# Cross attention on one core: the maxima of the next head group taken in pairs at the borders of scores and weighted sums

### What is the reference?

```python
x = x + xattn(layernorm(x), ctx)       # 256 tokens, D=256; context 4096 x 256; 16 heads, 4 kv heads, head 64
    # q = x Wq.T ; k = ctx Wk.T ; v = ctx Wv.T
    # scores = q k.T / 8 ; attn = softmax(scores) ; out = attn v ; out Wo.T
x = x + diff_attn(layernorm(x))        # two causal softmaxes, their difference normalised
x = x + moe(layernorm(x))              # top 8 of 64 experts and 2 shared ones
```

### Which lines change?

Singles between the scores go from blocks 1 to 6 (blocks 0 and 7 keep theirs). The fills become pairs: after the scores one in MX and one in S[0], after the second weighted sum one in MX (every second block), after the fourth one in S[1] and one in MX. A fill in S[0] or S[1] waits for the exponentials of the tile that was there; scores in them wait for the reduction. VectorE takes the late pairs after its last addition of the block, and the two subtractions of `q_low` move behind them.

```diff
-PLANS = (((3, 4), (9, 11)), ((1, 2, 3, 4, 5, 6), (8,)), ((1, 2, 3, 4, 5, 6), (8, 10)), ((1, 2, 3, 4, 5, 6), (8,)),
-         ((1, 2, 3, 4, 5, 6), (8, 10)), ((1, 2, 3, 4, 5, 6), (8,)), ((1, 2, 3, 4, 5, 6), (8, 10)), ((1, 2, 3, 4), ()))
+EARLY, MIDDLE = ((8, 2), (8, 0)), ((10, 2),)
+LATE = ((12, 1), (12, 2))
+PLANS = (((3, 4), ((9, 2),) + LATE), ((), EARLY + LATE), ((), EARLY + MIDDLE + LATE), ((), EARLY + LATE),
+         ((), EARLY + MIDDLE + LATE), ((), EARLY + LATE), ((), EARLY + MIDDLE + LATE[:1]), ((1, 2, 3, 4), ()))
...
+def free_at(i):
+    last = {}
+    for b in range(len(PLANS)):
+        one, two = tiles_at(b)
+        for banks, first, n in [([i % 2], i, 1) for _, i in one] + [([0, 1] if home == 2 else [2 + home], i, 2) for _, i, home in two]:
+            if first == i:
+                return max(last.get(k, 0) for k in banks)
+            for k in banks:
+                last[k] = first + n
+
+def scores_free(b, home):
+    return max([i + 2 for _, i, h in tiles_at(b)[1] if h == home], default=0)
...
-                src = (MX, ACC)[i // 2 % 2] if g == 0 else MX
+                src = (MX, ACC)[i // 2 % 2] if g == 0 else (S[0], S[1], MX)[home]
...
-                    for _, i in two[:1]:
-                        reduce_pair(g + 1, i)
+                    for p, i, home in two:
+                        if p < 10:
+                            reduce_pair(g + 1, i, home)
                     if g and g + 1 < KV and 2 <= b < 6:
                         invert(g - 1, b - 2)
-                    if g + 1 < KV and b == 0:
-                        q_low(g + 1, 0)
                     if g + 1 < KV and b == 7:
                         max_row(g + 1)
+                    for p, i, home in two:
+                        if p == 10:
+                            reduce_pair(g + 1, i, home)
                     if on_vector(T + 3):
                         vector_add(T + 3)
-                    for _, i in two[1:]:
-                        reduce_pair(g + 1, i)
-                    if g + 1 < KV and b == 1:
-                        q_low(g + 1, 1)
+                    for p, i, home in two:
+                        if p == 12:
+                            reduce_pair(g + 1, i, home)
+                    if g + 1 < KV and b < 2:
+                        q_low(g + 1, b)
...
+                    if home < 2:
+                        pe.wait_ge(probs_ready, last_read + 1)
...
                     if T >= 2:
                         pe.wait_ge(probs_ready, T - 1)
+                    if g + 1 < KV and t % 4 < 2 and t >= 4 and scores_free(t // 4 - 1, t % 4):
+                        pe.wait_ge(mx_reduced, reduced(g + 1) + scores_free(t // 4 - 1, t % 4))
...
-                            fill_pair(g + 1, i)
+                            fill_pair(g + 1, i, home, g * KT + 4 * b + 2 + home)
```

More of the change, by code:

```diff
@@ L70, in tiles_at @@
     one, two = PLANS[b]
-    return [(p, first + n) for n, p in enumerate(one)], [(p, first + len(one) + 2 * n) for n, p in enumerate(two)]
+    return [(p, first + n) for n, p in enumerate(one)], [(p, first + len(one) + 2 * n, home) for n, (p, home) in enumerate(two)]
+def free_at(i):
[9 more added lines that the diff above has]
+    return max([i + 2 for _, i, h in tiles_at(b)[1] if h == home], default=0)
 assert sum(len(one) + 2 * len(two) for one, two in PLANS) == FILLS
@@ L789, in q_low, with reduce_pair @@
                 nc.vector.tensor_tensor(lo[0:HD, :, j, :], qraw[half, 2 * g:2 * g + 2, :], hi[half, :, j, :], op=ALU.subtract).then_inc(q_lo, 1)
-            def reduce_pair(g, i):
+            def reduce_pair(g, i, home=2):
                 dve.wait_ge(mx_filled, reduced(g) + i + 2)
                 c, u = divmod(i, QT)
-                src = (MX, ACC)[i // 2 % 2] if g == 0 else MX
+                src = (MX, ACC)[i // 2 % 2] if g == 0 else (S[0], S[1], MX)[home]
                 nc.vector.tensor_reduce(mpart[:, c, u:u + 2], src[:], AX.X, ALU.max).then_inc(mx_reduced, 2)
@@ L1067, in _, with fill_waits @@
                     last.then_inc(q_psum, 1)
-            def fill_waits(g, i, n):
+            def fill_waits(g, i):
                 c, u = divmod(i, QT)
-                pe.wait_ge(mx_reduced, reduced(g) + max(i + n - 2, 0))
+                pe.wait_ge(mx_reduced, reduced(g) + free_at(i))
                 if i == 0:
@@ L1093, in fill_one, with fill_pair @@
                 c, u = divmod(i, QT)
-                fill_waits(g, i, 1)
+                fill_waits(g, i)
                 mm(MX[:, i % 2, :], Q1[g % 2][:, u * P:u * P + P], K1[g % 2][:, c * CHUNK:(c + 1) * CHUNK], start=True, stop=True).then_inc(mx_filled, 1)
-            def fill_pair(g, i):
+            def fill_pair(g, i, home=2, last_read=0):
                 c, u = divmod(i, QT)
@@ L1104, in fill_pair @@
                 else:
-                    fill_waits(g, i, 2)
-                dst = (MX, ACC)[i // 2 % 2] if g == 0 else MX
+                    fill_waits(g, i)
+                    if home < 2:
+                        pe.wait_ge(probs_ready, last_read + 1)
+                dst = (MX, ACC)[i // 2 % 2] if g == 0 else (S[0], S[1], MX)[home]
                 for w, (K, rows) in enumerate(((K2, slice(0, HD)), (K1, slice(HD, P)))):
@@ L1227, in place @@
                             fill_one(g + 1, i)
-                    for p, i in two:
+                    for p, i, home in two:
                         if p == here:
-                            fill_pair(g + 1, i)
+                            fill_pair(g + 1, i, home, g * KT + 4 * b + 2 + home)
             for g in range(KV):
```

### What did one profiled run look like?

The page is one execution under the profiler, slowest core; times in us unless marked ns, Lnnn a source line. Parts: engine busy times, 40 slices in busy tenths (PEclk is TensorE's granted clock), DMA queues, the critical chain, the costliest instruction groups (busy, mean ns, idle before and its releaser), DMA issues.

```text
span 525.8 us, 7196 instructions
## 1 busy us (share of the span) xinstructions
PE 501.5 (95%) x2567; PEld 327.7 (62%) x2567; DVE 356.0 (68%) x582; ACT 289.5 (55%) x494; POOL 322.3 (61%) x213
## 2 busy tenths in 40 slices
PE   7999989999999999999999999999999686899997
PEld 5778765655654645555556555555468443699996
DVE  3488884986766887867978851542454998326785
ACT  2767744543557654557756546354647786143552
POOL 2523536777778998978999978675777230002551
PEclk8999999999999999999999999999999678999999
DMA  6222002000000000000000434000094000015200
GB/s 219 81 80 81 1 1 92 1 0 2 0 2 0 2 0 0 1 0 2 0 2 1 161 142 178 0 0 2 1 316 164 1 1 2 0 48 169 91 22 20
DMA packets 16251, 24.79 MB, mean 47 GB/s; under 512 B 1622, under 2 KB 12504, under 8 KB 15832
## 3 DMA queue, kind: packets, MB, share of 16 engines
q1 hardware_dynamic: 16216, 24.34, 13.5%
HBM read 24.01 MB, written 0.33 MB: 46 GB/s over the span
## 4 chain that ended last, share of the span: by engine, by line
PE 83%; DVE 7%; ACT 3%; POOL 3%; issue 2%; DMA 1%; SPq 0%; DVEq 0%; POOLq 0%; ACTq 0%
PE ACC L1203 22%; PE S L1192 12%; PE S L1193 11%; PE MX L1095 6%; PE ACC L1416 6%; PE S L1383 6%; PE MX L1109 4%; PE S L1132 3%; PE S L1144 3%; PE S L1065 2%; DVE mpart L797 1%; PE S L1274 1%; POOL w1l L475 1%; DMA wq_sb<-wq_dram 1%; PE MX L1336 1%
## 5 line engine op out<-in xcount | busy, mean ns | idle before, releaser
L438 POOL TENSOR_TENSOR sum_p<-sum_p,probs 128x512 f32<-128x512 f32 (+1 forms) x123 | 220.0, 1789 | 47.9 <-ACT probs L589 34.1
L589 ACT ACTIVATE probs<-S 128x1024 f32<-128x1024 f32 x128 | 129.7, 1026 | 124.2 <-PE S L1193 117.3
L1203 PE MATMUL ACC<-probs,V 128*64 128x512 f32 x512 | 120.2, 601 | 0.0
L803 DVE TENSOR_REDUCE mpart<-MX 128x1 f32<-128x512 f32 x126 | 86.8, 691 | 31.0 <-PE MX L1095 30.2
L1192 PE MATMUL S<-Q,K 128*128 128x512 f32 x256 | 106.6, 416 | 0.5 <-ACT probs L589 0.4
L1193 PE MATMUL S<-Q,K 65*128 65x512 f32 x256 | 101.2, 395 | 0.0
L797 DVE TENSOR_REDUCE mpart<-MX 128x2 f32<-128x1024 f32 x49 | 59.9, 1221 | 19.0 <-PE MX L1109 16.9
L1192 PEld LDWEIGHTS S<-Q,K 128*128 128x128 f32 x256 | 48.5, 189 | 38.6 <-issue 25.1
L1203 PEld LDWEIGHTS ACC<-probs,V 128*64 128x64 f32 x512 | 32.6, 136 | 58.6 <-issue 51.8
L849 DVE TENSOR_TENSOR ACC<-ACC,probs 128x512 f32<-128x512 f32 x65 | 45.0, 692 | 31.4 <-ACT probs L589 31.2
L480 POOL TENSOR_TENSOR w2hl<-w_sb,w2hl 128x256 fp32r<-128x256 f32 x32 | 23.5, 738 | 51.5 <-ACT w2hl L505 41.5
(11 more groups left out here) (201 smaller groups left out, 872.1 us busy)
## 6 DMA issues: line engine op xcount, KB each, us to landing
w_sb<-w_dram SPq DMA_DIRECT2D x2, 4096.0 KB, 13.7
raw<-ctxT_dram SPq DMA_DIRECT2D x8, 512.0 KB, 3.7
spread<-cw_scratch SPq DMA_DIRECT2D x32, 128.0 KB, 3.0
sw_sb<-sw_dram SPq DMA_DIRECT2D x2, 1024.0 KB, 14.2
wq_sb<-wq_dram SPq DMA_DIRECT2D x1, 1024.0 KB, 6.7
wo_sb<-wo_dram SPq DMA_DIRECT2D x1, 1024.0 KB, 4.8
awk_sb<-awk_dram SPq DMA_DIRECT2D x2, 512.0 KB, 5.2
awq_sb<-awq_dram SPq DMA_DIRECT2D x1, 512.0 KB, 3.8
```

The lines of the kernel that those rows point to most:

```text
L438: nc.gpsimd.tensor_tensor(total[:, cols], total[:, cols], probs[:, T % RING, cols], op=ALU.add).then_inc(psum_added, 1)
L589: nc.scalar.activation(probs[:, T % RING], S[T % 2].rearrange("p u q -> p (u q)"), ACT.Exp, scale=XSCALE).then_inc(probs_ready, 1)
L803: nc.vector.tensor_reduce(mpart[:, c, u:u + 1], MX[:, i % 2, :], AX.X, ALU.max).then_inc(mx_reduced, 1)
L1203: last = mm(ACC[HD * b:HD * b + HD, 0, :], V[:, t, g * HD:g * HD + HD], probs[:, T % RING, b * 512:b * 512 + 512], start=(t == 0), stop=(t ...
```

### What were the times without the change?

| | before |
|---|---|
| median of 3 runs | 531.64 us |
| profiled execution | 527.63 us, span 525.8 us |
| busy TensorE / VectorE / ScalarE / GpSimd | 501.5 / 356.0 / 289.5 / 322.3 us |
| chain that ended last | TensorE 83%, VectorE 7%, ScalarE 3%, GpSimd 3% |
| single fills (L1095) | 126, 50.1 us |
| paired fills (L1109) | 98, 24.6 us |
| reduction of a single (L803) / of a pair in MX (L797) | 691 / 1221 ns |
| exp of a tile (L589) | 128, mean 1026 ns |

### Faster or slower?

Slower: a run takes 1.1% more time than it did.

| | before | after |
|---|---|---|
| median | 528.85 us (8 runs) | 534.04 us (8 runs) |
| ratio to before | 1 | 1.0107, 95% interval 1.0069 to 1.0145 |
| span of the profiled execution | 525.8 us | 531.5 us |
| TensorE / VectorE busy | 501.5 / 356.0 us | 501.8 / 344.9 us |

The ratio is taken over all the runs and is not the quotient of the medians (1.0098). The medians are 5.2 us apart; the interval of the ratio stands for 3.6 to 7.7 us. The 25 runs of before taken with the first experiments have a median of 527.17 us, and after lies 6.9 us above that. With equal mean granted clock, 0.979, the distance is 8.0 us (533.79 us in 4 runs of after, 525.80 us in 13 of those 25). So the change costs some 5 to 8 us.

What follows compares the result with a forecast made beforehand. TensorE was taken as the bound, 95% busy and 83% of the chain. Saving 0.6 us a block, less 0.55 us of waiting, left 1 to 2 us; VectorE waits cost 3 to 3.5 us: 533.3 us, range 526 to 541.

Steps and rivals of the forecast that it cites:

- three cases: Whole kernel against before: chance of faster 0.3, of no change 0.32, of slower 0.38.
- What TensorE saves: Blocks 1 to 6: six singles removed, 1.41 us, less the added pairs and shape changes; a block shrinks by 0.6 us.
- Singles between scores hide under exponentials: Score tiles: singles fill TensorE during exponentials, so 0.55 us of the 0.6 us returns as waiting, 18 times.
- another path: Without singles the fourth score tile starts at 3.48 us, after two exponentials of 1.09 us, instead of about 2.9 us.
- The wait on S[1]: Second tile of a block waits for the S[1] pair's maximum on VectorE; some 0.1 us shows 18 times.
- The reciprocals: Groups 1 and 2: reciprocals of 0.87 us precede the middle pair, adding about 0.4 us in four blocks.
- The other side: Pairs and return to scores cost less, waits hide in one another: 0.3 us a block stays, about 526 us; faster 0.3.

Runs made afterwards that it cites:

- the first experiments: Changed kernel with S[1] reduction halved 529.70 us, exponential halved 526.21 us, q_low ahead of late pairs 532.57 us; kernel before with only the pair in S[0] 530.28 us.

### Why the prediction had the direction right and the size too small

The forecast was 533.3 us, 1.7 us above the 531.64 us of before then known, with slower the likeliest of three cases at 0.38. The time was 534.04 us, but against 528.85 us for before, now from eight runs: the slowdown was 5.2 us, not 1.7. That the absolute number came so near is luck: the earlier three runs of before lay 2.8 us above the later median.

**The main cause** is that TensorE now waits twice among the scores of each block, and the two waits together take more than the pairs save. The six singles had filled the time that ScalarE's exponentials need; without them a later score tile waits for an exponential, the third when the second is in time, the fourth when the second is late. And the change adds a wait for VectorE: a late pair is put into S[1], which the second score tile of the next block needs, and its reduction is not done in time.

- With only that reduction shortened (half of its columns, 0.69 us instead of 1.22) the kernel took 529.70 us, a ratio of 1.0031 to before instead of 1.0107, and the three groups 6.1 us less.
- With only the exponential shortened (half of its columns, 0.60 us instead of 1.03) it took 526.21 us, and the three groups 7.8 us less. In the kernel before the same edit took 1.3 us from the three groups (525.03 us in all) and left blocks 2 to 6 as long as they were.
- With both shortened it took 520.32 us, 1.3% below before.

The blocks with four pairs (3 and 5) tell the whole sum:

| | singles (before) | pairs (change) |
|---|---|---|
| as it is | 9.34 us | 9.67 us |
| S[1] reduction halved | | 9.42 us |
| exponential halved | 9.35 us | 9.24 us |
| both halved | | 8.87 us |

The difference of 0.33 us is thus 0.55 and 0.25 us of waiting less 0.48 us saved, within 0.01 us. How the waiting is shared out depends on which is taken away first: beside the shortened exponential the wait on S[1] is worth 0.37 us (9.24 less 8.87) and not 0.25, and the other 0.43 us (9.67 less 9.24) and not 0.55.

- **What TensorE saves.** Forecast: 0.6 us a block. Measured: 0.48 us (9.35 less 8.87). The six singles took 1.35 us (first to last score matmul 4.98 us with them, 3.63 us without, no wait in either), forecast 1.41. The second pair at the border after the scores cost 0.23 us, as forecast. The two pairs after the weighted sums cost 0.67 us with the changes of tile shape: from the end of the last weighted sum (four take 3.48 us) to the next score it went from 0.10 to 0.77 us. The Trainium skill, "TensorEngine Tiling (Array Packing)", section Key Properties, says that changing the tiling mode drains TensorE; the trace agrees, with a gap of some 0.1 us ahead of each change. The first distance behind a change is 0.34 us, where fills and scores otherwise follow at 0.235 us, but so it is behind a mere wait (111.16 to 111.50 in after).
- **Singles between scores hide under exponentials.** Forecast: 0.55 us of the saving comes back as waiting. Measured: 0.55 us (9.42 less 8.87). With the S[1] reduction halved the third tile started at 2.32 us, when the first exponential had ended, instead of at 1.97; the fourth at 3.37 us instead of 2.92. That is 0.45 us: 0.35 us of waiting and 0.1 us for the slower first distance behind it. The other 0.1 us stands between the last score matmul and the first weighted sum (1.10 us from start to start instead of 0.99); what holds TensorE there is not shown, only that the shorter exponential ends it. The forecast had reached the same size by another path, the fourth tile waiting for the second exponential. That happens in the changed kernel, where the second tile is late (112.43), but with the reduction shortened the second exponential had ended 0.16 us before the fourth tile. In the kernel before, halving the exponential left these blocks at 9.35 us: nothing was waiting there.
- **The wait on S[1].** This is the step that was sized worst. Forecast: 0.1 us a block, from 0.6 us between fill and reduction, 1.22 us of reduction, and 1.7 us until the tile could start. Measured: the reduction ends 1.84 us after the fill's start, and TensorE starts another 0.15 us later, at 1.99 us, so 0.29 us late. The forecast had no term for that 0.15 us. Of the 0.28 us by which a regular block came out longer than forecast (0.33 instead of 0.05), 0.15 us is this wait and 0.12 us the smaller saving. The late second tile then delays its exponential, and the fourth tile waits for that one: the 0.29 us is not absorbed by the waits that were there, and 0.25 us stays at the end of the block. Blocks 2 to 5 show it in each group, blocks 6 and 7 0.2 us of it; over the three groups the shortened reduction took away 6.1 of the 7.4 us that the change adds there, 1.85 us of that in one block that stood out (below). The 1.2 us left are 0.9 us in the twelve blocks 2 to 5 (the other wait less the saving, 0.08 us each) and 1.2 us in three longer blocks at the start of groups 1 and 2, less some 0.9 us in blocks that are shorter than before (blocks 6, and block 1 of groups 0 and 1).
- **The reciprocals.** Forecast: 0.4 us more in four blocks of groups 1 and 2. It did not come: block 4 takes 10.24 and 10.25 us in groups 1 and 2, with a reciprocal, and 10.22 us in group 0, without. In block 4 of group 1 the reduction behind the reciprocal ends at 209.20, still before the pair that comes next in MX, at 209.46.
- **The order of q_low** (a subtraction that VectorE does in blocks 0 and 1 and that the change moved behind the late pairs). It had no term. One block took 11.82 instead of 10.25 us, another 10.34 instead of 9.67 (below). With `q_low` back ahead of the late pairs these two took 10.79 and 9.42 us, but the three groups only 1.1 us less in all, because instead the late pair in S[1] was reduced later, ahead of block 2 of each group.
- **The other side.** The forecast's strongest way to a faster kernel was that the waits hide in one another. They do so only at the third tile, where the tile late by S[1] and the first exponential end together: with the exponential halved alone the third tile still started at 2.34 us.

How it came to the block of 11.82 us, which starts at 177.98, and in the last two lines to that of 10.34 us, timeline of after:

```profile
178.97 2.53 POOL L468 TENSOR_TENSOR K<-kraw,K 64x512 fp32r<-64x512 f32 x2
...
180.32 4.08 DVE L811 TENSOR_TENSOR Q<-qraw,Q 64x512 fp32r<-64x512 f32 x1
...
181.47 7.99 POOL L460 TENSOR_TENSOR sum_p<-sum_p,probs 128x1024 f32<-128x1024 f32 x4
...
185.04 1.22 DVE L819 TENSOR_REDUCE mpart<-MX 128x2 f32<-128x1024 f32 x1
...
186.31 0.49 PE L1136 MATMUL MX<-K,Q 64*128 64x512 f32 x2 [0.96 <-DVE mpart L819]
...
252.07 2.83 DVE L899 TENSOR_TENSOR K<-kraw,K 64x512 fp32r<-64x512 f32 x1
...
255.01 0.50 PE L1136 MATMUL MX<-K,Q 64*128 64x512 f32 x2 [0.96 <-issue]
```

`q_low` was moved behind the late pairs and so ran while GpSimd did its work of the next block. It took 4.08 us, the reduction in MX began 2.29 us after its fill instead of 0.61 us, and the middle pair waited 0.96 us for it. It is a matter of meeting: in the kernel with the short S[1] reduction the same instruction started at 179.89 and took 1.01 us, and the block 9.97 us. What decides whether the two meet was not tried. In the block of 10.34 us `q_low` itself took 1.25 us, but it stood ahead of VectorE's subtraction of K, which then lasted 2.83 us beside an addition of GpSimd, to 254.90. The code lets the first fill of the block's second chunk of keys wait for that subtraction, and it started 0.96 us late, at 255.01. With `q_low` back in its place the subtraction of K took 1.40 us and the block 9.42 us.

### What carries over to other kernels?

A filler instruction between two that wait on another engine may cost nothing: before taking it out, ask when the next one would be released, not how long the filler is. Here six singles of 1.35 us together were worth 0.48 us on TensorE after the pairs had been added, and 0.55 us of waiting appeared in their place. A bank that holds scratch work is free for the main loop only after the whole way back: start of reading, reading, hand-over. Put the pair there whose reader has most time, and add the hand-over on both sides to the sum.

### What did the hardware show that I had not expected?

- From the end of the reduction of a pair in S[1] to the start of the score tile that waited for it: 0.14 to 0.15 us in 19 blocks of after (109.99 to 110.14). It is not the same for every wait on VectorE: from a reduction in MX to the fill that waited for it it was 0.05 us (186.26 to 186.31). Why the first is longer is not shown. From an exponential's end to TensorE it was 0.08 us (111.08 to 111.16), and 0.05 us in a block of the kernel before (239.59 to 239.64).
- A VectorE subtraction of two SBUF operands, 64x512, took from 0.67 to 4.08 us, the long ones beside work of GpSimd; reductions of a whole pair from PSUM stayed between 1.16 and 1.23 us throughout. The one of 4.08 us started at 180.32 and ended at 184.40. GpSimd's own subtraction ran from 180.21 to 181.50 and its first addition of the block from 181.47 to 183.85, and VectorE was done 0.55 us after that: as if nearly all of the subtraction came after both. That is inferred. The Trainium skill, "SBUF — State Buffer", section Who interferes with whom, says that a VectorE instruction with two SBUF inputs contends with a GpSimd instruction that reads SBUF, over a shared port pair that it calls an exclusive lock; the trace agrees in the times, though no run here shows the lock itself.
